# Products of the edge columns made by VectorE from PSUM instead of by GpSimd from SBUF, with one accumulating DMA issued later

### What does this kernel compute?

```python
def _grad(f, axis):   # central difference; one-sided at the two ends
    g = (roll(f, -1) - roll(f, 1)) * 0.5
    g[0] = (-3 f[0] + 4 f[1] - f[2]) * 0.5;  g[-1] = (3 f[-1] - 4 f[-2] + f[-3]) * 0.5
def _grad2(f, axis):  # second difference; one-sided at the two ends
    g = roll(f, -1) - 2 f + roll(f, 1)
    g[0] = 2 f[0] - 5 f[1] + 4 f[2] - f[3];  g[-1] likewise
Af = A_grid[None] * f[:, None];  Bf = B_grid[None] * f[:, None]
df = -(_grad(Af[:, 0], 1) + _grad(Af[:, 1], 2)) + 0.5 * (_grad2(Bf[:, 0], 1) + _grad2(Bf[:, 1], 2)
     + _grad(_grad(Bf[:, 2], 2), 1) + _grad(_grad(Bf[:, 2], 1), 2))
x = maximum(f + df * dt[:, None, None], 0)
hidden = gelu(x @ down_W.T + down_b)
hidden = hidden @ expert_W[id].T + expert_b[id] + domain_emb[id]
y = hidden @ up_W.T + up_b + x
out = layernorm(y) * ln_gamma + ln_beta
```

### What was edited?

VectorE makes de_part and yg_part, right behind Z, one half at a time, from the four end columns of u_ps in PSUM. GpSimd no longer makes them from u in SBUF for both halves at once. In the first half GpSimd issues the DMA that adds D to U behind C instead of ahead of it; in the second half it stays ahead of C.

```diff
@@ GpSimd, products(b, k, h)
-                ends = u[:, k, :, :].rearrange("p t (a q) -> p a t q", q=4)[:, 0:DD // 4:DD // 4 - 1, :, :]
-                if h == 0:
-                    if known(b):
-                        pool.wait_ge(s["edge_done"], b * 2)
-                    else:
-                        pool.wait_ge(s["edge_ready"], EDGE_OPS)
-                        pool.wait_ge(s["pads_zeroed"], 2)
-                        pool.wait_ge(s["z_ready"], 1)
-                    pool.tensor_tensor(out=de_part[:, :, :, :], in0=ends, in1=c_dedge[:, :, :, :], op=ALU.mult).then_inc(s["de_ready"], 1)
+                if h == 0 and not known(b):
+                    pool.wait_ge(s["edge_ready"], EDGE_OPS)
+                    pool.wait_ge(s["z_ready"], 1)
...
-                if h == 0 and known(b):
-                    pool.wait_ge(s["ghost_done"], b * 2)
 
                 pool.wait_ge(s["xp_done"], n + 1)
                 pool.wait_ge(s["d_done"], n + 1)
                 pool.wait_ge(s["edge_done"], n + 1)
-                if h == 0:
-                    pool.tensor_tensor(out=yg_part[:, :, :, :], in0=ends, in1=c_yghost[:, :, :, :], op=ALU.mult).then_inc(s["yg_ready"], 1)
-                else:
+                def add_d():
+                    pool.dma_start(U[:, h, :, :].rearrange("p t j -> p (t j)"), D[:, h, :, :].rearrange("p t j -> p (t j)"),
+                                   accum_op=ALU.add).then_inc(u_added[h], 16)
+                if h:
                     pool.tensor_tensor(out=Ym[:, h, :, 0:1], in0=u[:, k, :, H - 1:H], in1=c_ym[:, :, H - 1:H], op=ALU.mult).then_inc(s["ycol_done"], 1)
-                pool.dma_start(U[:, h, :, :].rearrange("p t j -> p (t j)"), D[:, h, :, :].rearrange("p t j -> p (t j)"),
-                               accum_op=ALU.add).then_inc(u_added[h], 16)
+                    add_d()
                 pool.wait_ge(s["w_ready"], n + 1)
                 pool.tensor_tensor(out=C[:, h, :, :], in0=f[:, k, :, J], in1=W[:, :, :], op=ALU.mult).then_inc(s["c_done"], 1)
+                if h == 0:
+                    add_d()
@@ VectorE, row_terms(b, k, h)
                 dve.tensor_tensor(out=Z[:, :, J], in0=u_ps[:, :, :], in1=c_z[:, :, J], op=ALU.mult).then_inc(s["z_done"], 1)
+                ends = u_ps[:, :, 0:4] if h == 0 else u_ps[:, :, H - 4:H]
+                if isinstance(b, int) and n == 0:
+                    dve.wait_ge(s["pads_zeroed"], 2)
+                if known(n, 2):
+                    dve.wait_ge(s["ghost_done"], n - 1)
+                dve.tensor_tensor(out=de_part[:, h, :, :], in0=ends, in1=c_dedge[:, h, :, :], op=ALU.mult).then_inc(s["de_ready"], 1)
+                dve.tensor_tensor(out=yg_part[:, h, :, :], in0=ends, in1=c_yghost[:, h, :, :], op=ALU.mult).then_inc(s["yg_ready"], 1)
...
-                dve.wait_ge(s["de_ready"], b + 1)
+                dve.wait_ge(s["de_ready"], n + 1)
                 dve.tensor_reduce(edge, de_part[:, h, :, :], AX.X, ALU.add).then_inc(s["edge_done"], 1)
...
-                dve.wait_ge(s["yg_ready"], b + 1)
+                dve.wait_ge(s["yg_ready"], n + 1)
                 dve.tensor_reduce(ghost, yg_part[:, h, :, :], AX.X, ALU.add).then_inc(s["ghost_done"], 1)
```

### What does the profiler show before the change?

The page is one execution under the profiler, slowest core; times in us unless marked ns, Lnnn a source line. Parts: engine busy times, 40 slices in busy tenths (PEclk is TensorE's granted clock), DMA queues, the critical chain, the costliest instruction groups (busy, mean ns, idle before and its releaser), DMA issues. The chain is left out here.

```text
span 674.3 us, 12847 instructions
## 1 busy us (share of the span) xinstructions
PE 610.0 (90%) x3889; PEld 460.5 (68%) x3889; DVE 589.8 (87%) x792; ACT 550.8 (82%) x1005; POOL 572.0 (85%) x524
## 2 busy tenths in 40 slices
PE   2057899999999999999999999999999999999994
PEld 2024777777777777777777777777777777777672
DVE  4918689899999999999999999999999999999875
ACT  4427598888988888888898888888889888888864
POOL 1523889999999999999999999999999999999961
PEclk9998899999999999999999999999999999999998
DMA  8887546766676666666667666666666766666442
GB/s 310 244 238 254 153 132 186 197 167 184 188 202 177 170 186 184 171 195 165 183 188 202 175 168 186 185 173 184 174 183 191 202 171 172 187 185 173 107 161 93
DMA packets 38369, 123.84 MB, mean 184 GB/s; under 512 B 8745, under 2 KB 9296, under 8 KB 33616
## 3 DMA queue, kind: packets, MB, share of 16 engines
q1 hardware_dynamic: 28848, 89.55, 36.9%
q0 software_dynamic: 9216, 33.56, 27.1%
q10 hardware_dynamic: 288, 0.52, 0.3%
HBM read 51.74 MB, written 38.31 MB: 134 GB/s over the span
## 5 line engine op out<-in xcount | busy, mean ns | idle before, releaser
L332 POOL TENSOR_TENSOR C<-f,W 128x1024 f32<-128x1024 f32 x64 | 172.1, 2689 | 0.8 <-ACT W L399 0.8
L337 POOL TENSOR_TENSOR Yp<-u,c_yp 128x1024 f32<-128x1024 f32 x64 | 152.0, 2375 | 0.0
L589 PE MATMUL y_ps<-comb,hT 128*128 128x512 f32 x256 | 131.0, 593 | 0.8 <-ACT hT L488 0.8
L391 ACT ACTIVATE u_ps<-f,dts 128x1024 f32<-128x1024 f32 x64 | 71.6, 1118 | 62.8 <-DVE V L765 62.8
L599 PE MATMUL x_ps<-xT,downT 128*128 128x512 f32 x256 | 115.2, 593 | 0.7 <-ACT xT L467 0.7
L591 PEld LDWEIGHTS y_ps<-wide,xbT 128*128 128x128 f32 x512 | 64.1, 140 | 67.5 <-issue 67.5
L803 DVE SCALAR_TENSOR_TENSOR g<-y_ps,rstd,beta 128x512 f32<-128x512 f32 x128 | 90.0, 745 | 6.8 <-issue 3.6
L789 DVE SCALAR_TENSOR_TENSOR y_ps<-y_ps,neg_mean,gamma 128x512 f32<-128x512 f32 x128 | 90.2, 751 | 3.9 <-ACT spent L447 3.9
L552 PE MATMUL x_ps<-wide,Yp 128*128 128x128 f32 x512 | 78.4, 275 | 13.3 <-POOL Yp L337 13.3
L447 ACT ACTIVATE spent<-y_ps,neg_mean 128x512 f32<-128x512 f32 x128 | 86.3, 682 | 0.0
L765 DVE TENSOR_TENSOR V<-u_ps,D 128x1024 f32<-128x1024 f32 x64 | 78.4, 1225 | 8.9 <-DVE u_ps L761 0.5
(11 more groups left out here) (101 smaller groups left out, 1213.7 us busy)
## 6 DMA issues: line engine op xcount, KB each, us to landing
f<-in_x_dram SPq DMA_DIRECT2D x32, 1024.0 KB, 4.8
U<-D POOLq DMA_DIRECT2D x64, 512.0 KB, 4.8
out_dram<-g SPq DMA_DIRECT2D x64, 512.0 KB, 2.7
comb<-comb_dram SPq DMA_DIRECT2D x32, 258.0 KB, 2.9
comb_dram<-staged SPq DMA_DIRECT2D x18, 258.0 KB, 2.5
c_xp<-in_L_cond_B_grid_dram SPq DMA_DIRECT2D x1, 1024.0 KB, 4.8
c_xm<-in_L_cond_A_grid_dram SPq DMA_DIRECT2D x1, 1024.0 KB, 7.0
c_yp<-in_L_cond_B_grid_dram SPq DMA_DIRECT2D x1, 1024.0 KB, 9.0
```

The lines of the kernel that those rows point to most:

```text
L332: pool.tensor_tensor(out=C[:, h, :, :], in0=f[:, k, :, J], in1=W[:, :, :], op=ALU.mult).then_inc(s["c_done"], 1)
L337: pool.tensor_tensor(out=Yp[:, h, :, 0:n], in0=u[:, k, :, lo:lo + n], in1=c_yp[:, :, lo:lo + n], op=ALU.mult).then_inc(s["y_done"], 1)
L589: pe.matmul(y_ps[t][:, :], hT[:, t * P:t * P + P], comb[:, k, 0:DD], start=True, stop=False, skip_group_check=True)
```

### How long did it take before?

| what | value |
|---|---|
| time, median of 3 runs | 672.81 us (671.63 to 674.92) |
| profiled execution, its own time | 676.11 us |
| its span in the trace | 674.3 us |
| TensorE busy | 610.0 us, 90% |
| VectorE (DVE) busy | 589.8 us, 87% |
| GpSimd (POOL) busy | 572.0 us, 85% |
| ScalarE (ACT) busy | 550.8 us, 82% |
| mean granted TensorE clock | 0.989 |

### What was predicted before the run?

GpSimd was taken to pace the kernel, with TensorE's own work next; of 14 us offered by TensorE's wait for Yp, about three quarters, 10.5 us, off 672.8 gave 662.5 us, between 657.5 and 670.5.

### Did it help?

The edit saved 2.8% of the run time.

The changed kernel takes 654.32 us (median of 6 runs, 653.53 to 656.21) against 672.86 us for the kernel before in the same comparison: ratio 0.9723, 95% interval 0.9706 to 0.974.

What follows compares the result with a forecast made beforehand.

Steps and rivals of the forecast that it cites:

- That GpSimd paces and TensorE is the next floor: Steady middle: GpSimd's gapless instructions pace the kernel; TensorE waits only for its Yp and sets the pace behind it.
- What GpSimd saves, put at 0.65 us a batch: GpSimd, each batch: dropping de_part saves 0.24 us and yg_part, up to the DMA issue, 0.43 us; about 0.65 us together.
- TensorE's wait as the ceiling, put at 0.46 us a batch or 14 us: TensorE's wait for Yp, 12.0 us in 26 batches, about 14 us over 32, is all a faster GpSimd can give.
- Three quarters of the ceiling, because three engines stand close together: About three quarters of 14 us realised, 10.5 us, since three engines then stand within some 0.3 us of each other.
- VectorE: four small operations, at most 0.68 us, against 0.94 us of wait lost: VectorE, each batch: four added operations at up to 0.17 us, de_part wait of 0.94 us gone; about even or slightly ahead.
- The risk that was named, 0.30 us for each operation that reads PSUM: VectorE would pace at 0.26 us a batch more than before, about 681 us; slower had a chance of 0.07.
- The DMA about 2 us later, with no new wait: First half's accumulating DMA is issued about 2 us later; about 0.5 us of slack before TensorE takes U, no new wait.

### Why the gain was larger than predicted

**The cause of the measured 18.5 us.** GpSimd, whose instructions stood back to back, paced the kernel at 18.70 us a batch. The change shortens the stretch of them that it touches (from the first instruction behind Yp to var_eps) by 0.72 us a batch, until TensorE's own work of 18.10 us is the floor; 0.60 us x 32 = 19 us. Part comes from the place of the DMA: with that moved alone, the kernel took 665.9 us against 674.7 us (ratio 0.9868, 0.9831 to 0.9905), and a batch 0.22 us less. The rest came with the products: with the two products put back on GpSimd as unused work, the changed kernel took 663.2 us and a batch 0.28 us more, although VectorE waited for nothing on GpSimd there. The products moved with the DMA left where it was were not measured.

**That GpSimd paces and TensorE is the next floor: right.** With C cut by a quarter, GpSimd lost 1.1 us of work a batch, and the batch stayed at 18.10 us, with TensorE waiting for no other engine in the middle. The chain of work that ended last lies on TensorE for 88% of the span, with and without that cut.

**What GpSimd saves, put at 0.65 us a batch: nearly right.** The stretch shrank by 0.72 us, from 6.07 to 5.35 us. But it was booked wholly as two products. Put back, they lengthened the stretch by 0.20 and 0.18 us; the place of the DMA gave 0.24 us of it, and 0.10 us lie between D and the product behind it, of unparted cause.

**TensorE's wait as the ceiling, put at 0.46 us a batch or 14 us: this is the step that failed.** The number was the idle time that the trace gives in front of the matmuls of Yp. That idle time begins at the end of the matmul before, which the trace models and does not measure, and the records overlap: undisturbed, Yp starts at 304.00 us while U's record lasts to 304.16 us (303.53 + 0.63, below). The stop is the distance between starts less the usual distance. In the timeline of the kernel before, at the wait:

```profile
311.78 0.64 PE L552 MATMUL x_ps<-wide,U 128*128 128x128 f32 x4
312.84 0.66 PE L552 MATMUL x_ps<-wide,Yp 128*128 128x128 f32 x4 [0.43 <-POOL Yp L337]
313.34 0.60 PE L552 MATMUL x_ps<-wide,Ym 128*128 128x128 f32 x4
```

In the kernel after, without a wait:

```profile
303.53 0.63 PE L545 MATMUL x_ps<-wide,U 128*128 128x128 f32 x4
304.00 0.60 PE L545 MATMUL x_ps<-wide,Yp 128*128 128x128 f32 x4
304.44 0.60 PE L545 MATMUL x_ps<-wide,Ym 128*128 128x128 f32 x4
```

From U to Yp 1.06 us pass before and 0.47 us after, 0.59 us more; the next group, Ym, loses another 0.06 us (0.50 us behind Yp, against 0.44). The stop was 0.65 us, not the 0.43 us that the row calls idle. The batches between 160 and 610 us became shorter by as much, from 18.74 us ((609.5 - 159.7) / 24, by the starts of u) to 18.10 us. Over all 28 batches it is 0.60 us, because the first three were shorter before (18.4 us). Over 32 batches the ceiling was 19 us.

On the busy time the Trainium skill has a rule: "Perfetto Trace Analysis", section "Identifying the Most-Contended Engine", holds that the busy share of matmuls is no good measure of how close a kernel is to its roofline, because they are pipelined, and sends the reader to the share of peak arithmetic reached and to the busy share of the weight loads. This case's traces agree with the rule: with two unused products on GpSimd, PE was busy 460.00 of 460 us, as in the changed kernel, while a batch took 18.38 instead of 18.10 us; the weight loads were busy 351.96 against 355.50 us.

**Three quarters of the ceiling, because three engines stand close together: wrong.** All of it was realised. After the change TensorE's matmuls and loads wait for no other engine between 160 and 620 us, and no distance from U to Yp there is above 0.48 us. GpSimd's slack is only about 0.1 us a batch (one product of 0.21 us put back cost 0.07 us), and that was enough. Ceiling and discount erred the same way: 14 x 3/4 = 10.5 us (which gives 662.3 us; 662.5 was written) against 18.5 us. By estimate, 19 us with the discount or 14 us without it would each have given some 659 us, against 654.3 measured: it took both to miss by 8 us.

**VectorE: four small operations, at most 0.68 us, against 0.94 us of wait lost: right in direction, too dear.** Each takes 0.16 to 0.17 us by its record, but the next instruction starts 0.08 us later (302.46, 302.54, 302.62), so the four take 0.32 us of VectorE's time. The risk that was named, 0.30 us for each operation that reads PSUM, did not occur.

**The DMA about 2 us later, with no new wait: right for this kernel.** No wait of the middle is put down to the DMA that adds D to U. Issued at 308.17 us, it lands 5.1 us later, near 313.3 us, and TensorE takes U of this half at 314.29 us: by this estimate about 1 us of slack, where 0.5 was put. Moved alone, in the kernel that GpSimd still paced, it did cause a wait, 7.1 us in 25 batches on the weight loads.

### What carries over to other kernels?

Measure a stop of TensorE by the distance between matmul starts, at the wait and at the same place without one, or by the length of a batch; the idle time in front of a matmul is too small, here 0.43 us for a stop of 0.65 us, and a distance longer by 0.11 us did not show in it at all. On an engine that paces with its instructions back to back, count everything from start to start, gaps behind small instructions and DMA issues included, before deciding which part of a change will pay. A small slack is no reason for a discount by itself: here the gain down to TensorE's floor came in full with some 0.1 us of slack on GpSimd.

### What did the runs show of the hardware?

A DMA issue on GpSimd directly behind a small product cost a gap that it did not cost behind a large one: 0.43 us from yg_part to the issue in the kernel before, against 0.21 us from yg_part to C and 2.30 us from a C of 2.36 us to the issue with the DMA moved alone. GpSimd spent 0.65 us on the issue in both places. A C behind the issue shows 2.69 us and one ahead of it 2.37 us, but that is no faster C: its record behind the issue starts while the issue's record of 0.93 us still runs, and issue and C together take 2.97 us in one order (315.86 to 318.83 before) and 2.98 us in the other (305.84 to 308.82 after).
